# Two of eight message tiles of a step formed by POOL and ACT from rows repeated through DRAM, in a four-layer graph network on eight cores

## The chip, the cores and the metric

The kernel runs on all 8 cores of one Trainium2 chip. Each core takes 16 of the 128 graphs and works alone; nothing passes between cores. The metric is the time on the device, in microseconds, of the slowest core. PE is TensorE (PEld its weight loads), DVE is VectorE, ACT is ScalarE, POOL is GpSimd and SP is SyncE.

## The reference

Four layers run over 128 graphs of 64 nodes with 128 features, each followed by a residual and a layer norm:

```python
# layer 0, twice (l = 0, 1)
ai = h @ wi.T;  aj = h @ wj.T
m = relu(ai[:, :, None, :] + aj[:, None, :, :] + b1)
h = h + (adj[..., None] * (m @ w2.T + b2)).sum(axis=2)
# layer 1
pre = (h_self @ A1_i)[:, :, None, :] + (h_nb @ A1_j)[:, None, :, :] + A1_b
scores = relu(pre) @ A2_w + A2_b;   masked softmax;   relu(h_self + attn @ h_nb)
# layer 2
h = relu(hi[:, :, None, :] + hj[:, None, :, :] + b1)
out = (adj[..., None] * (layernorm(h @ W2 + b2) * gamma + beta)).sum(axis=2)
# layer 3
relu((D^-1/2 (A + I) D^-1/2 @ x) @ W.T + b)
```

The sum over j is taken ahead of the product with w2, so what is wanted of a message layer is, for each node i, the sum over j of adj[i, j] * relu(a[i] + b1 + c[j]) in 128 features.

## The kernel before

A core's 16 graphs are 8 pairs (`NU`). A message step `s` handles one pair: steps 0 to 7 are the first pass of layer 0, 8 to 15 the second, 16 to 23 the last part of layer 2, where the rows of the adjacency are divided by the standard deviations found earlier. Between steps 15 and 16 stand layer 1 and the part of layer 2 that finds those deviations. Layer 3 ends the program. The order on each engine is written out by hand, and semaphores (`near[...]` for the message steps) join the engines.

A step has eight form tiles, numbered by `k` (0 to 3) and `b` (0 or 1). A tile is 128 partitions (the 64 nodes j of two graphs) by 1024 columns (8 nodes i by 128 features). Its way is this:

- PE projects the pair (`near_project(s+2)`, L313 and L277, placed in step s at k = 2) into `a` for the nodes i and `c` for the nodes j. For the second pass it first turns `x` (`near_turn`).
- ACT copies `a` out (`near_copy_ac`, L415), then `c` with both signs. **A(n)** below is the moment at which the copy of `a` for step n starts.
- POOL adds b1 and splits the sum into three bf16 parts in five instructions (`near_split`, L505 to L511). SP writes them by six DMAs into a few rows of `spread` (`near_flatten`).
- PE repeats a row of `a` over the partitions with a product by 0/1 columns, into the PSUM tensor `wide` (`near_spread`, L339, two products per tile). DVE takes max(`wide`, -c) into `pairs` (`near_form`, L482).
- PE sums over j with the adjacency in windowed columns (`near_weigh`, L352), two tiles at a time, four times a step, all four into the one PSUM tensor `sums_b`. `near_weigh(s, k)` stands two values of k later in the order, in part in step s+1.
- ACT copies the sums out (`near_copy_r`, L440, four instructions), POOL folds them (`near_select`, L517 and L520), PE adds what max(., -c) left out and turns the result (`near_gather`), ACT copies it (`near_copy_rt`), PE multiplies by w2 (`near_output`), ACT copies that (`near_copy_o`, L452), and POOL joins it to the residual (`near_finish`).

The first `near_weigh` of a step starts `sums_b` anew, so it waits until ACT has copied the sums of the step before:

```python
if k == 0:
    ...
    after(pe, near["r_out"], s)
```

PE's order inside step s, by k, is: spread (k, 0), one `near_weigh`, spread (k, 1), and then `near_output(s-2)` at k = 0, `near_turn(s+2)` at k = 1 (steps 6 to 13), `near_project(s+2)` at k = 2, `near_gather(s-1)` at k = 3. POOL also makes masks for layer 1 in step 3 and 4 and the layer 3 adjacency in step 5 (L1121, L1124, L1127, L1133).

## Time and profile before

| what | us |
|---|---|
| time of three runs, median (lowest to highest) | 516.63 (516.43 to 517.03) |
| the profiled execution's own time | 515.63 |
| its span, slowest core (the eight: 511.5 to 513.8) | 513.8 |
| busy in the span: PE / DVE / ACT / POOL | 466.9 / 411.0 / 229.3 / 197.2 |
| POOL rows of a step: L505 / L517, mean | 0.625 / 0.733 |
| bytes moved by DMA in the whole span | 8.19 MB |

The message steps take the stretches from about 13 to 180 us and from 417 to 500 us, and PE and DVE are busy nine tenths of both. In the page's slices the DMA engines are idle from about 40 us on but for the parts of `a`. Busy time of PE is from modelled ends of pipelined products.

### The profile page before, as it was taken

How to read it: one execution, taken by the hardware profiler on the slowest of the kernel's cores; microseconds unless marked ns; L12 is line 12 of the kernel's file. 1: busy time of each engine (PE TensorE's matmuls, PEld its weight loads, DVE VectorE, ACT ScalarE, POOL GpSimd, SP SyncE). 2: the span in 40 equal slices, each digit the busy share in tenths (PEclk: the TensorE clock that was granted, in tenths of full speed). 3: DMA queues.
4: the chain of work that ended last, by engine and by line, in shares of the span. 5: the costliest groups of instructions: out<-in, count | busy, mean ns of one | idle time of the engine just before them, and what ended most of it. 6: DMA issues, size and time to landing. Idle time of an engine off the chain costs nothing.

```text
span 513.8 us, 7232 instructions; the slowest of 8 cores (511.5 to 513.8 us)
## 1 busy us (share of the span) xinstructions
PE 466.9 (91%) x2666; PEld 170.0 (33%) x2666; DVE 411.0 (80%) x413; ACT 229.3 (45%) x422; POOL 197.2 (38%) x302
## 2 busy tenths in 40 slices
PE   2998999999999978796899999999999998999983
PEld 1233333333333323132133333333343323333332
DVE  5799999999999899777798564578646269999986
ACT  2024222322233337556567666776767532322223
POOL 2243776446455276986002000000004115556541
PEclk9999999999999999978799999999999999999995
DMA  3720000000000000000000000000000000000001
GB/s 105 216 89 10 9 9 15 10 9 10 15 10 9 0 1 1 1 0 2 0 0 1 1 1 0 0 1 0 0 2 8 9 0 15 9 10 10 9 0 41
DMA packets 12490, 8.19 MB, mean 16 GB/s; under 512 B 10272, under 2 KB 11168, under 8 KB 12456
## 3 DMA queue, kind: packets, MB, share of 16 engines
q1 hardware_dynamic: 11672, 6.20, 4.5%
q0 software_dynamic: 352, 1.08, 0.7%
q10 hardware_dynamic: 432, 0.46, 0.3%
q8 instruction: 21, 0.34, 0.3%
q14 instruction: 13, 0.11, 0.1%
HBM read 4.85 MB, written 0.52 MB: 10 GB/s over the span
## 4 chain that ended last, share of the span: by engine, by line
PE 68%; DVE 15%; issue 7%; ACT 7%; DMA 2%; POOL 1%; ACTq 0%; POOLq 0%; DVEq 0%
PE wide L921 19%; PE wide L339 13%; PE sums_b L352 13%; DVE pairs L482 8%; PE sums_b L940 3%; PE side L940 3%; DVE pairs L718 3%; PE sums_b L746 3%; PE misc L277 2%; PE side L659 2%; ACT pool_tile L734 2%; ACT pool_tile L928 1%; PE misc L367 1%; DVE node L632 1%; DMA rows<-in_row_pack 1%
## 5 line engine op out<-in xcount | busy, mean ns | idle before, releaser
L482 DVE TENSOR_TENSOR pairs<-wide,c_neg 128x1024 f32<-128x1024 f32 x186 | 219.4, 1218 | 21.0 <-PE wide L339 19.7
L339 PE MATMUL wide<-spread,sel 128*128 128x512 bf16 x372 | 114.0, 391 | 12.3 <-DVE pairs L482 7.9
L921 PE MATMUL wide<-pairs,w 128*128 128x512 f32 x256 | 120.9, 608 | 0.0
L895 DVE TENSOR_TENSOR pairs<-p,q 128x2048 f32<-128x2048 f32 x32 | 72.9, 2286 | 45.1 <-PE wide L921 32.3
L352 PE MATMUL sums_b<-pairs,windows 128*32 128x512 f32 x768 | 102.9, 609 | 0.5 <-DVE pairs L482 0.3
L928 ACT ACTIVATE pool_tile<-wide,cols 128x1024 f32<-128x1024 f32 x64 | 71.0, 1115 | 45.3 <-PE wide L921 44.8
L921 PEld LDWEIGHTS wide<-pairs,w 128*128 128x128 f32 x256 | 46.0, 191 | 68.2 <-issue 63.2
L339 PEld LDWEIGHTS wide<-spread,sel 128*128 128x128 bf16 x372 | 25.1, 98 | 109.7 <-DVE pairs L482 77.1
L505 POOL TENSOR_TENSOR a_full<-a_sb,rows 128x128 f32<-128x128 f32 x23 | 14.4, 625 | 89.2 <-ACT a_sb L415 89.1
L729 POOL TENSOR_TENSOR pool_tile<-p,q 128x2048 f32<-128x2048 f32 x12 | 43.2, 3622 | 9.9 <-PE sums_b L746 5.8
L718 DVE TENSOR_TENSOR pairs<-p,wide 128x2048 f32<-128x2048 f32 x20 | 44.5, 2273 | 1.0 <-ACT wide L690 1.0
L440 ACT ACTIVATE r_sb<-sums_b,block_of 128x128 f32<-128x128 f32 x92 | 26.2, 368 | 32.2 <-PE sums_b L352 32.2
L963 POOL TENSOR_TENSOR weights<-inv_rows,adj_rows 128x512 f32<-128x512 f32 x2 | 2.6, 1283 | 89.2 <-DVE inv_rows L957 89.2
L415 ACT COPY a_sb<-misc 128x128 f32<-128x128 f32 x24 | 6.3, 264 | 65.6 <-PE misc L277 53.5
L906 ACT ACTIVATE pairs<-pairs 128x2048 f32<-128x2048 f32 x17 | 32.3, 1902 | 0.8 <-DVE pairs L895 0.8
L517 POOL TENSOR_TENSOR r_half<-r_sb 128x256 f32<-128x256 f32 x23 | 16.9, 733 | 37.1 <-ACT r_sb L440 37.0
L352 PEld LDWEIGHTS sums_b<-pairs,windows 128*32 128x32 f32 x768 | 15.6, 108 | 41.5 <-issue 30.9
L734 ACT ACTIVATE pool_tile<-pool_tile 128x2048 f32<-128x2048 f32 x12 | 22.9, 1906 | 2.9 <-POOL pool_tile L729 2.9
L545 POOL TENSOR_TENSOR x<-f_sums,o_sb 128x128 f32<-128x128 f32 x22 | 10.1, 459 | 36.5 <-ACT o_sb L452 35.9
L452 ACT COPY o_sb<-misc 128x128 f32<-128x128 f32 x22 | 5.8, 265 | 39.0 <-PE misc L374 39.0
L447 ACT COPY rt_sb<-misc 128x128 f32<-128x128 f32 x24 | 6.3, 263 | 36.3 <-PE misc L369 36.3
L900 DVE TENSOR_SCALAR pairs<-pairs 128x2048 f32<-128x2048 f32 x15 | 19.1, 1275 | 0.5
(184 smaller groups left out, 517.3 us busy)
## 6 DMA issues: line engine op xcount, KB each, us to landing
spread<-parts SPq DMA_DIRECT2D x142, 16.0 KB
w<-in_mats SPq DMA_DIRECT2D x1, 768.0 KB, 10.5
rows<-in_row_pack SPq DMA_DIRECT2D x1, 640.0 KB, 8.6
adj_rows<-in_adj_rows_d POOLq DMA_DIRECT2D x1, 512.0 KB, 5.3
adj_loops<-in_adj_diag POOLq DMA_DIRECT2D x1, 512.0 KB, 6.7
x<-in_x_nodes SPq DMA_DIRECT2D x1, 512.0 KB, 9.5
x_t<-in_x_feats SPq DMA_DIRECT2D x1, 384.0 KB, 7.8
adj_blocks<-in_adj_cross SPq DMA_DIRECT2D x1, 320.0 KB, 7.2
```

The lines of the kernel that those rows point to most:

```text
L339: m = nc.tensor.matmul(near_bank(s, k, b)[:, h * CH:(h + 1) * CH], sel[:, 2 * b + h, :], spread[:, s % 2, k * CH:(k + 1) * CH], start=True ...
L352: m = nc.tensor.matmul(near_sums[32 * q:32 * q + 32, :], windows[:, s % 4, q, 32 * k:32 * k + 32], pairs[:, pairs_slot(s, k), q * CH:(q + ...
L440: m = nc.scalar.activation(r_sb[:, e, :], near_sums[:, e * D:(e + 1) * D], ACT.Copy, scale=block_of[:, e:e + 1])
L482: nc.vector.tensor_tensor(pairs[:, pairs_slot(s, k), b * 2 * CH:(b + 1) * 2 * CH].rearrange("p (i d) -> p i d", d=D), near_bank(s, k, b)[: ...
L718: nc.vector.tensor_tensor(tile_out(forms[:, form_slot("l1", g, n), :]), a, c, ALU.max).then_inc(l1["formed"], 1)
L729: nc.gpsimd.tensor_tensor(tile_out(pool_tile[:, m % 2, :]), a, c, ALU.subtract).then_inc(l1["pooled"], 1)
L734: nc.scalar.activation(pool_tile[:, m % 2, :], pool_tile[:, m % 2, :], ACT.Relu).then_inc(l1["relued"], 1)
L895: nc.vector.tensor_tensor(tile_out(forms[:, form_slot("l2", tile), :]), a, c, ALU.add).then_inc(l2["formed"], 1)
L906: nc.scalar.activation(slot, slot, ACT.Relu).then_inc(l2["relued"], 1)
L921: m = nc.tensor.matmul(wide[h][:, c * CH:(c + 1) * CH], w[:, W2C, :], forms[:, form_slot("l2", tile), (2 * h + c) * CH:(2 * h + c + 1) * C ...
L928: nc.scalar.activation(squares[:, tile % 2, h, :], wide[h][:, :], ACT.Square, bias=cols[:, C_B2C:C_B2C + 1]) \
L940: m = nc.tensor.matmul(scores[g][32 * q:32 * q + 32, :], window_mean[:, 31 - t:63 - t], squares[:, tile % 2, q // 2, (q % 2) * CH:(q % 2 + ...
```

## The change

From step 2 on, the tiles (k = 1, b = 1) and (k = 3, b = 1) no longer pass PE and DVE. POOL's `a + b1` (now kept for two steps, `a_full[:, s % 2]`) is written to DRAM by two DMAs (`near_keep`), and four DMAs read it back, each row repeated over 64 partitions, into two of four buffers `a_wide` (`near_widen`, 1 MB a step). POOL adds c (`near_add`, 128x1024), ACT rectifies in place (`near_rectify`), PE sums from there. The steps' split is shared: POOL three instructions (`near_full`, `near_rest`, `near_low`), ACT two (`near_high`, `near_mid`); steps 0, 1, 16 and 17 still use `near_split`. The correction in `near_gather` leaves out the columns of POOL's tiles. Two PSUM buffers are taken in turn (`near_wide`). The term with beta in layer 2 is put into `xs2` ahead (`add_beta`). Buffers are shared to make room. The core of the diff:

```diff
+def near_by_pool(s, k, b):
+    return s >= 2 and b == 1 and k % 2 == 1
...
         def near_spread(pe, s, k, b):
-            n = 8 * s + 2 * k + b
+            if near_by_pool(s, k, b):
+                return
+            n = NEAR_DVE.index((s, k, b))
...
         def near_weigh(pe, s, k):
-            pe.wait_ge(near["maxed"], 8 * s + 2 * k + 2)
+            pe.wait_ge(near["maxed"], maxed_through(s, k))
+            if near_by_pool(s, k, 1):
+                pe.wait_ge(near["rectified"], added_through(s, k))
...
         def near_act_out(act, s):
-            if s - 2 >= (NEAR_L0 if l2b(s) else 0):
+            done = s - 2 >= (NEAR_L0 if l2b(s) else 0)
+            if done:
                 near_copy_rt(act, s - 2)
+            near_rectify(act, s, 1)
+            if done:
                 near_copy_o(act, s - 2)
...
+        def near_act_parts(act, s):
+            last = NEAR if l2b(s) else NEAR_L0
+            if s + 2 < last:
+                near_high(act, s + 2)
+            near_rectify(act, s, 3)
+            if s + 2 < last:
+                near_mid(act, s + 2)
...
+        def near_add(g_eng, s, k):
+            m, slot = NEAR_POOL.index((s, k, 1)), near_slot(s, k, 1)
+            g_eng.wait_ge(widened[slot], 32 * (m // WIDE_SLOTS + 1))
+            g_eng.wait_ge(near["c_out"], s + 1)
...
+            if s in (NEAR_L0, NEAR_L0 + 1):
+                g_eng.wait_ge(l2["scored"], NG * TILES - 1 + slot // 2)
+            nc.gpsimd.tensor_tensor(near_pooled[:, slot, :].rearrange("p (i d) -> p i d", d=D),
+                                    a_wide[slot].rearrange("p (i d) -> p i d", d=D),
+                                    c_pos[:, s % 4, 1, :].unsqueeze(1).to_broadcast([P, 8, D]), ALU.add) \
+                .then_inc(near["added"], 1)
...
         def near_pool(g_eng, s):
             first, last = (NEAR_L0, NEAR) if l2b(s) else (0, NEAR_L0)
+            near_add(g_eng, s, 1)
+            if first + 2 <= s + 1 < last:
+                near_low(g_eng, s + 1)
             if s - 2 >= first:
                 near_finish(g_eng, s - 2)
             if s - 1 >= first:
                 near_select(g_eng, s - 1)
             if s + 2 < last:
-                near_split(g_eng, s + 2)
+                near_full(g_eng, s + 2)
+            near_add(g_eng, s, 3)
+            if s + 2 < last:
+                near_rest(g_eng, s + 2)
...
+        def near_keep(sp, s):
+            sp.wait_ge(near["split"], 5 * s + 1)
+            after(sp, near["added"], added_through(s - 4))
+            for par in range(2):
+                sp.dma_start(a_kept[s % 4, par], a_full[N + par::2, s % 2, :]).then_inc(kept[s % 2], 16)
...
+        def near_widen(sp, s):
+            sp.wait_ge(kept[s % 2], 32 * (s // 2))
+            for k in (1, 3):
+                for par in range(2):
+                    rows_of = a_kept[s % 4, par].rearrange("(q k i) d -> k q (i d)", q=2, k=4)[k]
+                    sp.dma_start(a_wide[slot][par * N:(par + 1) * N, :].rearrange("p (q c) -> p q c", q=2),
+                                 rows_of.unsqueeze(0).to_broadcast([N, 2, CH])).then_inc(widened[slot], 16)
...
         def near_sp(sp, s):
-            after(sp, near["spreaded"], 8 * (s - 1))
+            after(sp, near["spreaded"], maxed_through(s - 2))
+            if s >= 2:
+                near_keep(sp, s)
             for part in range(PARTS if s > 0 else PARTS - 1):
+                if part == PARTS - 1 and s >= 2:
+                    near_widen(sp, s)
                 near_flatten(sp, s, part, flat[s % 2])
```

On POOL, one step of the first pass, from the first instruction after the copy of `a`. Before (`a_full` to `parts` is the split, `f_sums` and `x` are `near_finish`, `r_half` and `r_own` are `near_select`):

```order
L505 TENSOR_TENSOR a_full<-a_sb,rows 128x128
L506 TENSOR_TENSOR parts<-a_sb,rows 128x128
L508 TENSOR_TENSOR a_rest<-a_full,parts 128x128
L509 TENSOR_TENSOR parts<-a_full,parts 128x128
L511 TENSOR_TENSOR parts<-a_rest,parts 128x128
L560 TENSOR_SCALAR f_sums<-rows,node 128x128
L564 TENSOR_TENSOR f_sums<-f_sums,x 128x128
L545 TENSOR_TENSOR x<-f_sums,o_sb 128x128
L517 TENSOR_TENSOR r_half<-r_sb 128x256
L520 TENSOR_TENSOR r_own<-r_half 128x128
```

And the same stretch of POOL now, with line numbers of the changed kernel (`pool_tile` holds POOL's tiles, `room` is three of the four `a_wide` buffers):

```order
L567 TENSOR_TENSOR a_full<-a_sb,rows 128x128
L623 TENSOR_TENSOR pool_tile<-room,c_pos 128x1024
L580 TENSOR_TENSOR a_rest<-a_full,parts 128x128
L623 TENSOR_TENSOR pool_tile<-room,c_pos 128x1024
L589 TENSOR_TENSOR parts<-a_rest,parts 128x128
L683 TENSOR_SCALAR f_sums<-rows,node 128x128
L687 TENSOR_TENSOR f_sums<-f_sums,x 128x128
L668 TENSOR_TENSOR x<-f_sums,o_sb 128x128
L640 TENSOR_TENSOR r_half<-r_sb 128x256
L643 TENSOR_TENSOR r_own<-r_half 128x128
```

Two instructions of the split have left for ACT, and the adds of tiles (s, 3, 1) and (s+1, 1, 1) stand between `a_full` of step s+2 and whatever follows it.

On ACT, one step of the second pass. Before (`rt_sb` and `o_sb` belong to step s-2, `r_sb` to step s-1, `xt_near` to `c_pos` to step s+2):

```order
L447 COPY rt_sb<-misc 128x128
L452 COPY o_sb<-misc 128x128
L440 ACTIVATE r_sb<-sums_b,block_of 128x128 x4
L410 COPY xt_near<-misc 128x128
L415 COPY a_sb<-misc 128x128
L419 ACTIVATE c_neg<-misc 128x256
L420 COPY c_pos<-misc 128x256
L432 COPY windows<-adj_blocks 128x16x8
```

And now:

```order
L500 COPY rt_sb<-misc 128x128
L634 ACTIVATE pool_tile<-pool_tile 128x1024
L505 COPY o_sb<-misc 128x128
L493 ACTIVATE r_sb<-sums_b,block_of 128x128 x4
L462 COPY xt_near<-misc 128x128
L467 COPY a_sb<-misc 128x128
L472 ACTIVATE c_neg<-misc 128x256
L473 COPY c_pos<-misc 128x256
L485 COPY windows<-adj_blocks 128x16x8
L576 CAST parts<-a_full 128x128
L634 ACTIVATE pool_tile<-pool_tile 128x1024
L585 CAST parts<-a_rest 128x128
```

The rectifying of tile (s, 1, 1) stands ahead of the copy of the sums (`r_sb`), and that of (s, 3, 1) behind the copies for step s+2.

## Rows read from the trace of the kernel before

**Rows 1.** The view of stretches: busy us by engine, granted clock, DMA share, GB/s.

```profile
100.00:120.00 20.00, 19.69 (x138) 7.40 (x134) 18.59 (x17) 5.67 (x22) 9.80 (x22) 1.00 0.05 11
```

**Rows 2.** Groups by form, 40 to 165 us: count, busy us, mean ns, idle before.

```profile
L482 DVE TENSOR_TENSOR pairs<-wide,c_neg 128x1024 f32<-128x1024 f32 x99 | 116.5, 1219 | 7.6 <-PE wide L339 6.8
```

**Rows 3.** The chain that ended last, one piece of it: start, us, what.

```profile
103.03 0.54 PE wide L339 x2
```

**Rows 4.** The timeline, one step: start us, us, engine, line, operation, idle before and releaser.

```profile
110.80 1.14 ACT L440 ACTIVATE r_sb<-sums_b,block_of 128x128 f32<-128x128 f32 x4 [1.19 <-PE sums_b L352]
...
112.07 0.17 PEld L352 LDWEIGHTS sums_b<-pairs,windows 128*32 128x32 f32 x8 [0.42 <-issue]
...
114.54 0.27 ACT L415 COPY a_sb<-misc 128x128 f32<-128x128 f32 x1 [2.45 <-PE misc L277]
...
114.88 0.46 POOL L505 TENSOR_TENSOR a_full<-a_sb,rows 128x128 f32<-128x128 f32 x1 [1.60 <-ACT a_sb L415]
...
115.30 0.46 POOL L506 TENSOR_TENSOR parts<-a_sb,rows 128x128 bf16<-128x128 f32 x1
```

**Rows 5.** The timeline of POOL, 56 to 100 us.

```profile
56.43 2.78 POOL L1121 TENSOR_SCALAR xs<-adj_rows 128x1024 f32<-128x1024 f32 x1
...
59.29 1.05 POOL L1124 TENSOR_SCALAR mask<-xs 128x1024 f32<-128x1024 f32 x1
...
66.66 2.77 POOL L1127 TENSOR_SCALAR fill<-xs 128x1024 f32<-128x1024 f32 x1
...
76.65 2.38 POOL L1133 TENSOR_TENSOR adj_loops<-adj_loops,ident 128x1024 f32<-128x1024 f32 x1
```

**Rows 6.** The page, costliest groups.

```profile
L729 POOL TENSOR_TENSOR pool_tile<-p,q 128x2048 f32<-128x2048 f32 x12 | 43.2, 3622 | 9.9 <-PE sums_b L746 5.8
...
L734 ACT ACTIVATE pool_tile<-pool_tile 128x2048 f32<-128x2048 f32 x12 | 22.9, 1906 | 2.9 <-POOL pool_tile L729 2.9
...
L517 POOL TENSOR_TENSOR r_half<-r_sb 128x256 f32<-128x256 f32 x23 | 16.9, 733 | 37.1 <-ACT r_sb L440 37.0
```

**Rows 7.** The timeline near 395 us.

```profile
393.74 1.90 ACT L906 ACTIVATE pairs<-pairs 128x2048 f32<-128x2048 f32 x1
...
395.53 0.26 ACT L415 COPY a_sb<-misc 128x128 f32<-128x128 f32 x1
...
395.63 2.29 DVE L895 TENSOR_TENSOR pairs<-p,q 128x2048 f32<-128x2048 f32 x1 [2.08 <-PE wide L921]
...
395.86 2.38 POOL L505 TENSOR_TENSOR a_full<-a_sb,rows 128x128 f32<-128x128 f32 x1 [6.24 <-ACT a_sb L415]
```

**Rows 8.** The timeline: the copies of `a` for steps 4, 15, 19, 23; first L718.

```profile
42.20 0.27 ACT L415 COPY a_sb<-misc 128x128 f32<-128x128 f32 x1 [2.60 <-PE misc L277]
...
155.01 0.27 ACT L415 COPY a_sb<-misc 128x128 f32<-128x128 f32 x1 [2.45 <-PE misc L277]
...
181.20 4.47 DVE L718 TENSOR_TENSOR pairs<-p,wide 128x2048 f32<-128x2048 f32 x2
...
430.53 0.27 ACT L415 COPY a_sb<-misc 128x128 f32<-128x128 f32 x1 [3.62 <-PE misc L277]
...
471.97 0.27 ACT L415 COPY a_sb<-misc 128x128 f32<-128x128 f32 x1 [2.60 <-PE misc L277]
```

**Rows 9.** The timeline: staging of x ahead of layer 1.

```profile
163.51 1.65 ACT L645 ACTIVATE xs<-x,node 128x128 f32<-128x128 f32 x4 [0.96 <-DVE node L632]
```

**Rows 10.** The timeline: the weights of layer 2's second half.

```profile
429.54 1.29 POOL L963 TENSOR_TENSOR weights<-inv_rows,adj_rows 128x512 f32<-128x512 f32 x1 [5.54 <-DVE inv_rows L957]
```

**Rows 11.** The view of stretches, 26 to 28 us, and the page's DMA issues.

```profile
26.00:28.00 2.00, 1.55 (x12) 0.27 (x10) 2.00 (x3) 0.00 (x0) 0.00 (x0) 1.00 1.00 385
...
adj_rows<-in_adj_rows_d POOLq DMA_DIRECT2D x1, 512.0 KB, 5.3
```

**Rows 12.** The view of stretches, 215 to 225 us.

```profile
215.00:220.00 5.00, 2.39 (x56) 0.86 (x48) 4.88 (x5) 3.72 (x4) 3.11 (x2) 0.92 0.01 3
...
220.00:225.00 5.00, 4.77 (x24) 0.75 (x24) 4.63 (x4) 3.74 (x3) 5.00 (x3) 0.50 0.00 0
```

More of the change, by code:

```diff
@@ L116, in group_of, with maxed_through, added_through @@
     return [u in units for units in norm_groups(n)].index(True)
+def near_by_pool(s, k, b):
+    return s >= 2 and b == 1 and k % 2 == 1
+NEAR_TILES = [(s, k, b) for s in range(NEAR) for k in range(4) for b in range(2)]
+NEAR_DVE = [tile for tile in NEAR_TILES if not near_by_pool(*tile)]
+NEAR_POOL = [tile for tile in NEAR_TILES if near_by_pool(*tile)]
+WIDE_SLOTS = 4
+def maxed_through(s, k=3):
+    return sum(tile[:2] <= (s, k) for tile in NEAR_DVE)
+def added_through(s, k=3):
+    return sum(tile[:2] <= (s, k) for tile in NEAR_POOL)
 def after(eng, semaphore, count):
@@ L351, in near_weigh @@
             for q in range(4):
+                if near_by_pool(s, k, q // 2):
+                    tile = near_pooled[:, near_slot(s, k, 1), (q % 2) * CH:(q % 2 + 1) * CH]
+                else:
+                    tile = pairs[:, pairs_slot(s, k), q * CH:(q + 1) * CH]
                 m = nc.tensor.matmul(near_sums[32 * q:32 * q + 32, :], windows[:, s % 4, q, 32 * k:32 * k + 32],
-                                     pairs[:, pairs_slot(s, k), q * CH:(q + 1) * CH], start=(k == 0), stop=(k == 3))
+                                     tile, start=(k == 0), stop=(k == 3))
             m.then_inc(near["weighted"], 1)
@@ L499, in near_split @@
                 eng.wait_ge(flat[s % 2], flat_count(s - 2))
-            if s == 2:
-                eng.wait_ge(flat_low, 32)
-            b1 = rows[:, R_B1L2 if l2b(s) else R_B1[s // NU], :]
+                eng.wait_ge(kept[s % 2], 32 * ((s - 2) // 2))
             high, mid, low = (parts[:, s % 2, n, :] for n in range(PARTS))
-            a = a_sb[:, s % 2, :]
-            unit.tensor_tensor(a_full[:, :], a, b1, ALU.add).then_inc(near["split"], 1)
-            unit.tensor_tensor(high, a, b1, ALU.add).then_inc(near["split"], 1)
+            a, full = a_sb[:, s % 2, :], a_full[:, s % 2, :]
@@ L507, in near_split @@
+            unit.tensor_tensor(full, a, near_b1(s), ALU.add).then_inc(near["split"], 1)
+            unit.tensor_tensor(high, a, near_b1(s), ALU.add).then_inc(near["split"], 1)
             eng.wait_ge(near["split"], 5 * s + 2)
-            unit.tensor_tensor(a_rest[:, :], a_full[:, :], high, ALU.subtract).then_inc(near["split"], 1)
-            unit.tensor_tensor(mid, a_full[:, :], high, ALU.subtract).then_inc(near["split"], 1)
+            unit.tensor_tensor(a_rest[:, :], full, high, ALU.subtract).then_inc(near["split"], 1)
@@ L513, in near_select, with near_rectify @@
+        def near_rectify(act, s, k):
+            if not near_by_pool(s, k, 1):
+                return
+            slot = near_pooled[:, near_slot(s, k, 1), :]
+            act.wait_ge(near["added"], added_through(s, k))
+            nc.scalar.activation(slot, slot, ACT.Relu).then_inc(near["rectified"], 1)
         def near_select(g_eng, s):
```

133 lines of the change are left out of this document (101 added, 32 removed).

## Prediction

> **What bounds the kernel now.** I read the page first, for the share of each engine, then the view of stretches, then one step in the timeline, and last the chain of waits. In a typical stretch of message steps PE is busy 19.69 of 20 us and DVE 18.59, while ACT has 5.67 and POOL 9.80 [rows 1]. A step takes 10.1 us: eight DVE forms of 1.22 us are 9.8 of it [rows 2], and PE is as full. The two alternate and neither gives way alone. ACT and POOL wait for them: ACT's copy of the sums sat idle 1.19 us ahead, POOL's first instruction of the split 1.60 us [rows 4].
>
> One detail decides this forecast. PE's first summing product of a step may start only once ACT has copied the sums of the step before. In the row that copy ends at 110.80 + 1.14 = 111.94, and PE's weight load for the product starts at 112.07 [rows 4]. It fits, with 0.13 us to spare.
>
> **What the change takes away.** From step 2 on, 22 steps lose two DVE forms (44 x 1.22 = 53.7 us of DVE) and two pairs of spreading products, 0.54 us each in the chain [rows 3]. If nothing else ended last, PE would set the step at 10.1 - 2 x 0.54 = 9.0 us. Two forms fewer in DVE's 9.8 us leave 7.3, so DVE is out of the way.
>
> **What it adds, one by one.** POOL adds: the trace holds one instruction of the same shape, an f32 add of 128x1024 with the second operand repeated over the middle dimension, 2.38 us [rows 5]. Nearest otherwise is the 128x2048 form of layer 1, 3.62 us, half of which is 1.81 [rows 6]; there both operands are repeated. I take 2.38 and keep 1.81 to 2.78 (the slowest POOL row of this size [rows 5]) as ends. The Trainium skill (GPSIMD Engine Reference, Performance versus the Vector engine) has a POOL add of two f32 inputs of 2048 columns at 4497 ns, an estimate of 2.25 us for 1024, nearer to the row that I take; by it the step below would be 0.26 us shorter. ACT rectifies: 1906 ns for 2048 columns [rows 6] and 0.27 for 128 [rows 4] give 0.855 us per 1000 columns and 1.03 us for 1024. Back to back, ACT starts the next instruction 0.11 us before the end of the last (393.74 + 1.90 against 395.53 [rows 7]). ACT's two more small copies lie in idle time. POOL's busy time of a step is 4.9 us [rows 1], less two split instructions of 0.46, plus 4.76, so 8.7 us: it would fit alone.
>
> **The wait that it makes.** By the order, POOL takes after `a_full` of step n: add (n-2, 3, 1), `a_rest`, add (n-1, 1, 1). ACT rectifies that second tile ahead of copying o and the sums of step n-2, and PE's first product of step n-1 waits for those sums; the projection for step n+1 stands behind that product, and the copy of `a` for n+1 comes from it. So a loop closes once a step. From A(n), the start of the copy of `a`:
>
> - to POOL's `a_full` 114.88 - 114.54 = 0.34, and to the next POOL instruction 115.30 - 114.88 = 0.42 [rows 4];
> - add 2.38, `a_rest` 0.42, add 2.38;
> - handing to ACT 0.07 (114.88 less the copy's end at 114.81 [rows 4]), rectify 1.03 - 0.11, copy of o 0.27 - 0.11, copy of the sums 1.14;
> - handing to PE 0.07, and from the load of the summing product to the next A, 114.54 - 112.07 = 2.47 [rows 4].
>
> The sum is 10.77 us, against 10.1 now. The shorter PE and the shorter DVE wait inside it; nobody gains. Queued behind the waiting product on PE are the second spread, the projection and all of k = 3; behind the rectifying on ACT stand the copy of the sums and the copy of `a`.
>
> **The sum over the program.**
>
> - First steps: DMAs for step 2 are issued while the last weights load, and the third part of `a` is behind the wait for the rows from DRAM. I put A(4) 0.7 us later (0 to 2).
> - A(4) to A(15), 11 steps: now 155.01 - 42.20 = 112.8 [rows 8]. After: 11 x 10.77 = 118.5, and the masks and the adjacency of layer 3 (2.78 + 1.05 + 2.77 + 2.38 = 9.0 [rows 5]) stand between `a_rest` and the second add, in the loop; before, idle time took them. 127.5, so +14.7.
> - Entry to layer 1: ACT stages x (1.65 us, at 163.51, A(15) + 8.5 [rows 8, 9]) behind the rectifying of (14, 3, 1). Second add done at A(15) + 5.94, sums copied + 8.23, POOL's select (0.73 [rows 6] and one of 0.46 as in [rows 4]) to 9.5, add to 11.9, rectify to 13.0: 4.5 later. The fourth linear copy waits in the same way for (15, 3, 1), 4.5 us behind its place, of which the PE work that has gone (four spreads) and its stalls take some 2.6. Together +6.4 until the first form of layer 1, now at 181.20 [rows 8].
> - Layer 1 and the middle of layer 2: 0. `add_beta` gives POOL 16 small instructions where it is idle.
> - Entry to steps 16 to 23: POOL's weights (1.29 us at 429.54 [rows 10]) wait for DVE's last reciprocal, some 0.8 earlier with a form less, at 428.7. Behind them now: add 2.38, rectify 0.92, copy of the sums 1.14, two handings 0.14, PE 2.47. A(19) is 437.0, now 430.53: +6.5. Before, the weights held up nobody.
> - A(19) to A(23): 4 x 10.77 = 43.1 against 471.97 - 430.53 = 41.4 [rows 8]: +1.6. The tail gives 0.8 more, and a spread less among the last tiles of layer 2 -0.5.
> - PE's clock: after a stretch with PE busy 2.39 of 5 us the granted clock was 0.50 for the next 5 us (1.2 of 2.4 GHz) [rows 12]. PE will idle some 5 us at both entries and in steps 3 to 5. I add 1.0.
>
> That is 0.7 + 14.7 + 6.4 + 6.5 + 1.6 + 0.3 + 1.0 = 31.2. The profiled execution took 515.63, so 546.8; the median of the runs is 1.0 above it: 548.
>
> **The port.** When DVE ran a two-input SBUF form of 2.29 us, a POOL add of 128 columns begun 0.23 us later took 2.38 instead of 0.46 [rows 7]. The message forms read one input from PSUM, and beside them L1133 and its neighbours ran at full pace, so the adds should not stop DVE, nor the reverse. The Trainium skill (SBUF — State Buffer, Who interferes with whom) says the same: a DVE instruction with one SBUF input does not contend. Only `add_beta` meets the two-input forms; each of its 16 may wait up to 2.4 us, in idle time of over 100 us.
>
> **Rivals.**
>
> 1. POOL's add runs at the pace of layer 1's form, 1.81 us. The loop is then 9.6 us, 15 loops shed 1.14 each, the two entries 2.3: 548 - 19 = 529. For it: 12 rows of 3.62. Against it: the one row of the very shape.
> 2. PE sets the pace, as the change intends: 22 x 1.08 = 23.8 less, 493. It needs the loop under 9.0 us, so adds of 1.5 us or less, or the copies of the sums to come free of the rectifying; the order speaks against both. The loop is neutral at 10.1, adds of 2.05.
> 3. The megabyte comes late. Rows are needed about 12.9 us after A(n) (one loop and 2.1), and SP, with 12 issues, can ask for them from about 5 and has asked by 7. At 385 GB/s [rows 11] they land 2.7 us on; at 512 KB in 5.3 us [rows 11] 10.6 on, with the third part of `a` behind them at 19 or 20. A step would grow by up to 3.5 us, 570 to 620. All cores drew the first rate together at the start, so I hold to that.
>
> **Chances and range.** The forecast 0.66 (own range 536 to 560: an add 0.15 off either way is 5 us, the entries 4, the clock 3), rival 1 0.13, rival 2 0.10, rival 3 0.09, and 0.02 for within 0.2% of now, which is about what a measurement of this kernel can tell. Faster by over 0.2%: rival 2 and a little of rival 1, 0.12; slower 0.86. The range takes in rival 1 and stops short of rivals 2 and 3: 521 to 566.
>
> **What would show it.** A(n) spaced 10.8 us in steps 8 to 14 and 13 to 15 us in steps 4 to 7; PE idle ahead of the first summing product of a step, released by ACT's `r_sb`; DVE idle 3 us a step; POOL's add at 2.4 us with nothing idle between `a_full` and the second add; `widened` never the last releaser. The forecast is wrong if `r_sb` starts as soon as PE has summed, if POOL waits for DMA ahead of the add, or if A(n) are 9 us apart.

## The result and the profile after

| | before | changed |
|---|---|---|
| time, median of the runs | 516.63 us | 576.87 us (571.52 to 579.91, 4 runs) |
| the profiled execution's own time | 515.63 us | 579.91 us |
| its span, slowest core | 513.8 us | 577.6 us |
| spans of the eight cores | 511.5 to 513.8 us | 559.5 to 577.6 us |

The ratio of the changed kernel to the one before is 1.115, with a 95% interval of 1.104 to 1.127. Executions that were slowed on the chip at a lower granted clock, such as one of 565.04 us of the kernel before, are left out of all times and ratios here. The forecast was 548 us in a range of 521 to 566. The direction was right, and the time lies 29 us above the forecast and outside the range.

The page of the changed kernel, first its busy times, then the groups (count, busy us, mean ns, idle before and what ended it) and the DMA issues (count, KB, us to landing):

```profile
PE 468.3 (81%) x2578; PEld 166.8 (29%) x2578; DVE 362.1 (63%) x369; ACT 279.3 (48%) x506; POOL 291.4 (50%) x306
...
L550 DVE TENSOR_TENSOR pairs<-wide,c_neg 128x1024 f32<-128x1024 f32 x143 | 172.8, 1222 | 130.3 <-PE wide L377 129.0
L400 PE MATMUL sums_b<-pairs,windows 128*32 128x512 f32 x592 | 111.2, 664 | 28.7 <-ACT r_sb L493 26.7
...
L377 PE MATMUL wide<-spread,sel 128*128 128x512 bf16 x286 | 94.3, 418 | 29.2 <-DMA spread<-parts 27.5
...
L634 ACT ACTIVATE pool_tile<-pool_tile 128x1024 f32<-128x1024 f32 x44 | 46.6, 1059 | 92.1 <-POOL pool_tile L623 92.1
L623 POOL TENSOR_TENSOR pool_tile<-room,c_pos 128x1024 f32<-128x1024 f32 x33 | 77.7, 2357 | 18.9 <-PE sums_b L1106 13.6
...
room<-a_kept SPq DMA_DIRECT2D x66, 256.0 KB, 5.7
```

The forms still take 1222 ns each (1219 before [rows 2]), and DVE now idles 130 us ahead of them. POOL's add takes 2357 ns and ACT's rectifying 1059, as forecast. PE waits for two things. One was in the forecast: ACT's `r_sb`, 26.7 us. The other had a price only in rival 3: the DMA that fills `spread`, 27.5 us.

A step in which no transfer is late, in the timeline (start us, us, what, idle before and releaser):

```profile
119.77 0.27 ACT L467 COPY a_sb<-misc 128x128 f32<-128x128 f32 x1 [2.45 <-PE misc L307]
120.12 0.46 POOL L567 TENSOR_TENSOR a_full<-a_sb,rows 128x128 f32<-128x128 f32 x1 [1.60 <-ACT a_sb L467]
120.53 2.37 POOL L623 TENSOR_TENSOR pool_tile<-a_last,c_pos 128x1024 f32<-128x1024 f32 x1
122.86 0.43 POOL L580 TENSOR_TENSOR a_rest<-a_full,parts 128x128 f32<-128x128 f32 x1
123.25 2.36 POOL L623 TENSOR_TENSOR pool_tile<-room,c_pos 128x1024 f32<-128x1024 f32 x1
125.64 1.06 ACT L634 ACTIVATE pool_tile<-pool_tile 128x1024 f32<-128x1024 f32 x1 [1.30 <-POOL pool_tile L623]
126.61 0.25 ACT L505 COPY o_sb<-misc 128x128 f32<-128x128 f32 x1
126.75 1.16 ACT L493 ACTIVATE r_sb<-sums_b,block_of 128x128 f32<-128x128 f32 x4
128.05 1.06 PE L400 MATMUL sums_b<-pairs,windows 128*32 128x512 f32 x8 [0.32 <-ACT r_sb L493]
130.51 0.27 ACT L467 COPY a_sb<-misc 128x128 f32<-128x128 f32 x1 [2.45 <-PE misc L307]
```

This is the forecast loop, link by link: 10.74 us from one copy of `a` to the next, where the working gave 10.77. Nothing stands idle between `a_full` and the end of `r_sb` but the handings. What the forecast lacked is in the step that follows:

```profile
128.03 2.39 SPq L742 DMA_DIRECT2D spread<-parts  x2
```
```profile
136.28 1.03 PE L377 MATMUL wide<-spread,sel 128*128 128x512 bf16 x2 [3.50 <-DMA spread<-parts]
...
137.25 1.94 PE L400 MATMUL sums_b<-pairs,windows 128*32 128x512 f32 x8
```

SP issued the low part of `a` behind four widening transfers. PE got it 8.2 us later and had idled 3.50 us. The next summing products then took 1.94 us instead of the 1.06 of the step before. That step took 16.2 us, 5.5 more than its neighbour.

### The profile page after: what moved, and what is told of

Its sections match the earlier page's. It is cut to its first block, busy times and chain, and to the rows that moved or that the text cites. A ratio compares the mean times of both kernels' runs of the same rounds, so it can differ in the third digit from the quotient of the medians.

```text
span 577.6 us, 7366 instructions; the slowest of 8 cores (559.5 to 577.6 us)
## 1 busy us (share of the span) xinstructions
PE 468.3 (81%) x2578; PEld 166.8 (29%) x2578; DVE 362.1 (63%) x369; ACT 279.3 (48%) x506; POOL 291.4 (50%) x306
## 4 chain that ended last, share of the span: by engine, by line
PE 40%; ACT 10%; POOL 8%; issue 7%; DMA 4%; SPq 2%; DVE 2%; POOLq 0%; ACTq 0%; DVEq 0%
PE wide L1087 17%; POOL pool_tile L623 5%; PE sums_b L400 4%; DMA spread<-parts 4%; PE sums_b L1106 3%; PE side L1106 3%; PE sums_b L910 3%; PE wide L377 2%; ACT pool_tile L898 2%; PE side L821 2%; ACT r_sb L493 2%; ACT pool_tile L1094 1%; SPq L763 1%; PE side L910 1%; POOL r_half L640 1%
## 5 line engine op out<-in xcount | busy, mean ns | idle before, releaser
L550 DVE TENSOR_TENSOR pairs<-wide,c_neg 128x1024 f32<-128x1024 f32 x143 | 172.8, 1222 | 130.3 <-PE wide L377 129.0
L400 PE MATMUL sums_b<-pairs,windows 128*32 128x512 f32 x592 | 111.2, 664 | 28.7 <-ACT r_sb L493 26.7
L377 PE MATMUL wide<-spread,sel 128*128 128x512 bf16 x286 | 94.3, 418 | 29.2 <-DMA spread<-parts 27.5
L634 ACT ACTIVATE pool_tile<-pool_tile 128x1024 f32<-128x1024 f32 x44 | 46.6, 1059 | 92.1 <-POOL pool_tile L623 92.1
L623 POOL TENSOR_TENSOR pool_tile<-room,c_pos 128x1024 f32<-128x1024 f32 x33 | 77.7, 2357 | 18.9 <-PE sums_b L1106 13.6
L377 PEld LDWEIGHTS wide<-spread,sel 128*128 128x128 bf16 x286 | 21.2, 103 | 98.5 <-DVE pairs L550 37.4
L400 PE MATMUL sums_b<-pool_tile,windows 128*32 128x512 f32 x176 | 48.8, 635 | 0.0
L493 ACT ACTIVATE r_sb<-sums_b,block_of 128x128 f32<-128x128 f32 x92 | 26.4, 374 | 16.3 <-PE sums_b L400 16.3
L567 POOL TENSOR_TENSOR a_full<-a_sb,rows 128x128 f32<-128x128 f32 x20 | 9.2, 458 | 47.2 <-ACT a_sb L467 47.2
L717 POOL TENSOR_SCALAR f_sums<-rows,node 128x128 f32<-128x128 f32 x8 | 12.4, 1550 | 29.5 <-PE side L816 28.9
L623 POOL TENSOR_TENSOR pool_tile<-a_last,c_pos 128x1024 f32<-128x1024 f32 x11 | 26.0, 2360 | 0.0
```

The lines of the kernel that those rows point to most:

```text
L377: m = nc.tensor.matmul(near_bank(s, k, b)[:, h * CH:(h + 1) * CH], sel[:, 2 * b + h, :], spread[:, s % 2, k * CH:(k + 1) * CH], start=True ...
L400: m = nc.tensor.matmul(near_sums[32 * q:32 * q + 32, :], windows[:, s % 4, q, 32 * k:32 * k + 32], tile, start=(k == 0), stop=(k == 3))
L493: m = nc.scalar.activation(r_sb[:, e, :], near_sums[:, e * D:(e + 1) * D], ACT.Copy, scale=block_of[:, e:e + 1])
L550: nc.vector.tensor_tensor(pairs[:, pairs_slot(s, k), b * 2 * CH:(b + 1) * 2 * CH].rearrange("p (i d) -> p i d", d=D), near_bank(s, k, b)[: ...
L623: nc.gpsimd.tensor_tensor(near_pooled[:, slot, :].rearrange("p (i d) -> p i d", d=D), a_wide[slot].rearrange("p (i d) -> p i d", d=D), c_p ...
L634: nc.scalar.activation(slot, slot, ACT.Relu).then_inc(near["rectified"], 1)
```

## The experiments

The theory after the result was this. The loop of 10.74 us is what the change costs where nothing else is late. On top of it come late transfers, and stretches in which PE runs at half clock after a gap. The rival was that the loop is not the cause, but transfers, SP's issues or ACT's order. The diffs are against the changed kernel.

**thin.** The transfers nearly without their bytes.

```diff
+                reached = N if s in (2, 3) else 8
...
-                    sp.dma_start(a_wide[slot][par * N:(par + 1) * N, :].rearrange("p (q c) -> p q c", q=2),
-                                 rows_of.unsqueeze(0).to_broadcast([N, 2, CH])).then_inc(widened[slot], 16)
+                    sp.dma_start(a_wide[slot][par * N:par * N + reached, :].rearrange("p (q c) -> p q c", q=2),
+                                 rows_of.unsqueeze(0).to_broadcast([reached, 2, CH])).then_inc(widened[slot], 16)
```

> The changed kernel, but from step 4 on each row is repeated over 8 of the 64 partitions instead of 64 (the other partitions keep old rows, so the sums of POOL's tiles are not those wanted). The issues, the waits and every instruction of the engines stay; the 1 MB per step falls to 128 KB. Theory D (the loop of 10.8 us as predicted, and on top of it the lateness of transfers that stand in line with the megabyte): A(n) spaced 10.7 to 10.8 in steps 8 to 15 with no longer ones, the flattened rows landing about 2 to 3 us after their issue, in all 545 to 552. Theory L (the loop is longer for another reason, such as SP's issues, ACT's order or the clock): 565 to 578, as the changed kernel.

Measured 564.35 us (ratio 1.093, 1.092 to 1.095), between the two expectations and nearer to the second. From A(8) to A(15), and again from A(20) on, every step takes 10.72 or 10.73 us. So late transfers are 12.5 us of the changed kernel's time, and the loop stands when they are gone. Steps 2 and 3 keep their full transfers in this run, and A(4) is as late as in the changed kernel. The other 16 us above the forecast have to be something else. The view of stretches (us busy by engine and count, granted clock, DMA share, GB/s) and rows of one step of thin show two places:

```profile
60.00:77.00 17.00, 11.55 (x73) 4.20 (x71) 8.38 (x7) 4.88 (x14) 12.34 (x12) 0.80 0.07 16
...
118.00:150.00 32.00, 27.85 (x189) 9.71 (x189) 21.85 (x19) 15.10 (x45) 26.03 (x31) 1.00 0.10 25
...
192.00:197.00 5.00, 0.32 (x3) 0.06 (x1) 1.43 (x2) 2.60 (x5) 5.00 (x3) 0.93 0.01 2
197.00:202.00 5.00, 5.00 (x20) 2.44 (x21) 1.23 (x1) 0.59 (x1) 1.02 (x3) 0.50 0.01 3
```
```profile
64.37 2.78 POOL L1288 TENSOR_SCALAR xs<-adj_rows 128x1024 f32<-128x1024 f32 x1
67.24 1.04 POOL L1291 TENSOR_SCALAR mask<-xs 128x1024 f32<-128x1024 f32 x1
68.26 2.33 POOL L623 TENSOR_TENSOR pool_tile<-room,c_pos 128x1024 f32<-128x1024 f32 x1
...
73.02 1.94 PE L400 MATMUL sums_b<-pairs,windows 128*32 128x512 f32 x8 [5.07 <-ACT r_sb L493]
...
77.24 0.27 ACT L467 COPY a_sb<-misc 128x128 f32<-128x128 f32 x1 [4.36 <-PE misc L307]
```

The masks stand in the loop, as forecast, ahead of the second add. The step from A(5) at 60.88 to A(6) at 77.24 takes 16.36 us, where 10.72 + 2.78 + 1.04 would be 14.54. The missing 1.8 us is the clock. PE waited 5.07 us for the longer loop, its granted clock fell, and from its first summing product to the copy of `a` it then took 4.22 us (73.02 to 77.24) instead of the 2.46 of the undisturbed step above (128.05 to 130.51). The next two steps have 2.2 and 1.3 us over their own such sums, and the same stretch of PE is 2.0 and 1.4 us longer in them: 5.1 of the 5.3 us of the three steps. Ahead of layer 1, PE did 0.32 us of work in 5, and the next 5 us ran wholly at 0.50 (1.2 of 2.4 GHz).

**low_first.** The order in SP's queue.

```diff
-                if part == PARTS - 1 and s >= 2:
-                    near_widen(sp, s)
                 near_flatten(sp, s, part, flat[s % 2])
+            if s >= 2:
+                near_widen(sp, s)
```

> The changed kernel with SP's four widening issues behind the two of the low part instead of ahead of them. Theory Q (the late low part is what the spreads wait for, by its place in the line): the low part lands 2 to 3 us after its issue, the spreads no longer wait for DMA, POOL gets its rows in time, 548 to 555. Theory B (the megabyte is simply too slow beside the other cores): the wait moves to POOL's add, which then waits for room<-a_kept, and the time stays within 1% of the changed kernel or gets longer, 570 to 590.

574.45 us (ratio 1.114, 1.109 to 1.118), 2.4 us from the changed kernel: theory Q fell, theory B held. PE no longer waits for `spread`, and POOL waits for its rows instead. The waits for DMA from 44 to 200 us (in all, times, longest), of this run and then of the changed kernel:

```profile
POOL pool_tile L623 <- DMA room<-a_kept: 8.5, 6, 3.4
```
```profile
PE wide L377 <- DMA spread<-parts: 11.4, 4, 4.4
```

**own_rows and own_2k.** Other data in the same transfers. The diff is that of own_2k. In own_rows the packets came out as 4 KB and half as many, so "the same" in its expectation does not hold of packets, and own_2k was run for that.

```diff
+                    own = x_nodes.rearrange("(z p) u d -> p z (u d)", z=2)[:, :, par * CH:(par + 1) * CH]
                     sp.dma_start(a_wide[slot][par * N:(par + 1) * N, :].rearrange("p (q c) -> p q c", q=2),
-                                 rows_of.unsqueeze(0).to_broadcast([N, 2, CH])).then_inc(widened[slot], 16)
+                                 own).then_inc(widened[slot], 16)
```

> The changed kernel, where the four widening transfers of a step read 512 KB of the core's own node features twice, every 2 KB packet from an address of its own, instead of the same rows of the scratch 64 times over (POOL's tiles are not those wanted). Bytes, packets, issues and waits are the same. Theory Bytes (the packets are slow because 8 cores draw a megabyte each per step): the time stays at 572 to 582, and the packets of 2 KB keep a mean near 140 ns. Theory Address (reading the same address 64 times is what makes them slow): they fall to the 84 ns that such packets take in the kernel before, and the time comes near the thin run, 562 to 567.

> As own_rows (the widening transfers read the core's own node features, each address once or twice, POOL's tiles are not those wanted), but with the two halves of a row from places apart, so that the packets are of 2 KB again, as many as in the changed kernel, where own_rows had half as many of 4 KB. own_rows took 16 us off the changed kernel, which either of two things can have done. Theory Address (64 reads of one address are slow): own_2k is like own_rows, 558 to 564. Theory Packet (512 packets of 2 KB a step are slower and hold up the small ones more than 256 of 4 KB): like the changed kernel, 570 to 580.

561.18 and 562.21 us (ratios 1.088, 1.084 to 1.091, and 1.089, 1.087 to 1.091). As many bytes as in the changed kernel are read, and nearly all waits for DMA are gone: steps of 10.7 us from step 8 on. The size of a packet makes no clear difference. The 84 ns expected for packets of 2 KB did not come: over the eight cores those of own_2k take 135 ns in the median and in the mean, and those of the changed kernel 108 in the median, but 140 in the mean. The rate tells more. Four stretches of 1 us, the first of own_2k, the others of the changed kernel:

```profile
136.00:137.00 1.00, 1.00 (x9) 0.16 (x9) 0.94 (x1) 0.01 (x1) 0.92 (x2) 1.00 1.04 250
```
```profile
129.00:130.00 1.00, 1.00 (x12) 0.69 (x10) 0.30 (x1) 0.00 (x0) 0.26 (x1) 1.00 0.98 84
130.00:131.00 1.00, 1.00 (x14) 0.40 (x15) 0.92 (x1) 0.49 (x3) 0.14 (x1) 1.00 1.04 82
133.00:134.00 1.00, 0.00 (x0) 0.00 (x0) 0.00 (x0) 0.34 (x1) 1.00 (x3) 1.00 1.07 310
```

At the same DMA share near 1.0 the changed kernel moves 82 to 84 GB/s for some microseconds and then 310, where own_2k moves 216 to 311 in every microsecond near full share from 100 to 180 us. From 90 to 190 us a transfer lands after 4.1 us there and 6.7 here.

**copies, copies8 and own_repeat.** Is it the repeated address, or the fresh scratch?

```diff
-                sp.dma_start(a_kept[s % 4, par], a_full[N + par::2, s % 2, :]).then_inc(kept[s % 2], 16)
+                sp.dma_start(a_kept[s % 4, par * COPIES:(par + 1) * COPIES].rearrange("c p d -> p c d"),
+                             a_full[N + par::2, s % 2, :].unsqueeze(1).to_broadcast([N // 2, COPIES, D])) \
+                    .then_inc(kept[s % 2], 16)
...
+                for q in range(2):
+                    rows_of = a_kept[s % 4].rearrange("g (q k i) d -> q k g (i d)", q=2, k=4)[q, k]
+                    sp.dma_start(a_wide[slot][:, q * CH:(q + 1) * CH],
+                                 rows_of.unsqueeze(1).to_broadcast([2 * COPIES, N // COPIES, CH])) \
+                        .then_inc(widened[slot], 16)
```

> The changed kernel, all of its computation, but the rows are written to DRAM in four copies by the same two transfers (128 KB a step instead of 32), and each is read back for a quarter of the partitions, so that an address is read 16 times instead of 64. As many issues, bytes and packets of 2 KB are read as before. own_rows and own_2k, which read other data at addresses of their own, had steps of 10.7 us and 561 to 562. Theory Address (the repeats of one address are what slows them): most of that comes back, 560 to 568, hardly a wait for spread left in steps 8 to 15. Rival (it was the scratch itself, just written, or the wait for the write, that was slow): 570 to 580.

> As the run copies (all of the computation, each row of the scratch in copies), but eight copies instead of four, read back by groups of 8 partitions. In copies the packets of 2 KB were fast (84 ns in the median), yet the DMA share stood at 0.5 while they ran, which is what half of the engines gives; its outermost count was 8. Here it is 16. Theory Address: with 16 engines at work and each reading a copy of its own, the rate is that of own_2k, 230 to 250 GB/s, few waits for spread are left, 560 to 568. Rival (freshly written scratch is slow to read in any layout, and the copies' writes come on top): 572 to 600.

> As own_2k (the widening transfers read the core's own node features, which were in DRAM before the start; POOL's tiles are not those wanted), but each transfer reads two rows of 2 KB 64 times over, as the changed kernel does with its scratch. Bytes, packets, engines, issues and waits are those of the changed kernel; only the data is not freshly written. Theory Address: the repeats alone slow the reads, stretches at a DMA share near 1.0 with 80 to 110 GB/s appear, as in the changed kernel, and the time is 570 to 580. Rival (the fresh scratch is what is slow): like own_2k, 230 to 250 GB/s while they run, 559 to 565.

copies took 600.10 us, worse than the changed kernel, and both its expectations missed. A row in the middle of its transfers shows why:

```profile
135.00:136.00 1.00, 1.00 (x9) 0.50 (x5) 0.12 (x1) 0.00 (x0) 0.45 (x1) 1.00 0.53 201
```

The share is 0.53 where the changed kernel has 1.0 (and 0.78 at most in any microsecond from 70 to 200 us), which reads as half of the DMA engines standing still. The Trainium skill (DMA: Bandwidth & Descriptors, Why a DMA increments its semaphore by 16 and not by 1) says that a transfer runs on the largest number of engines up to 16 that divides the slowest dimension of both sides. That is 8 here, and this row agrees. copies8 has 16 there. It has stretches such as the one below, and it takes 571.96 us (1.106 to 1.110), 5 us under the changed kernel and at the near end of what its rival had (572 to 600); it writes 256 KB a step besides.

```profile
131.00:132.00 1.00, 1.00 (x10) 0.23 (x3) 0.26 (x1) 0.00 (x0) 0.79 (x2) 1.00 1.07 299
```

own_repeat answers the question. It reads old input data, each address 64 times, and took 592.51 and 594.72 us, more than the 570 to 580 expected. The slow stretches are there, and worse:

```profile
107.00:108.00 1.00, 1.00 (x8) 0.00 (x0) 0.41 (x1) 0.00 (x0) 0.58 (x2) 0.50 1.08 92
```

So 64 reads of one address are slow without fresh data. Whether it is the one address, or that all reads of a transfer fall on a few KB, was not separated. It stays open why the input's rows are worse than the scratch's, and why copies8 doesn't reach own_2k: its repeats, its writes or the fresh data. That the eight cores disturb each other in this is only argued.

**sums_first and thin_sums.** The loop cut.

```diff
                 near_copy_rt(act, s - 2)
-            near_rectify(act, s, 1)
...
                 near_copy_r(act, s - 1)
+            near_rectify(act, s, 1)
```

> The changed kernel with ACT's rectifying of tile (s, 1, 1) behind the copy of the sums of step s-1 instead of ahead of it. Theory Loop (the loop over POOL's second add sets the undisturbed step): an undisturbed step falls from 10.7 to between 9.0 and 9.7 us (PE's own work 9.0, POOL's 8.7 to 9.5), 14 to 20 such steps give 12 to 25 us, so 550 to 565. Rival (transfers set the pace now): steps become no shorter on the mean, only POOL and PE wait more for DMA, 570 to 578.

> The thin run (rows repeated over 8 partitions from step 4 on) and the rectifying of (s, 1, 1) behind the copy of the sums, together. Theory (transfers and loops add up: thin took 12.5 us off, sums_first 17): undisturbed steps at 10.35 us, set by the next loop, copy of a, POOL's first add, rectifying of (s-2, 3, 1), cast, copy of rt, PE's output product to the next projection; no step above 10.4 from step 8 on, no time at half clock there, and 543 to 550 in all. Rival (the order of sums_first gained only by easing the transfers): 555 to 564.

557.82 us (1.079 to 1.086) and 543.87 us (1.052 to 1.056). Two instructions in another order give 19.1 us, and 20.5 where the transfers are thin. So the loop is the cause of a large part, and its rival fell. Yet the undisturbed step only came down to 10.35 us, not to the 9.0 to 9.7 first expected. One step of thin_sums:

```profile
128.97 0.27 ACT L467 COPY a_sb<-misc 128x128 f32<-128x128 f32 x1 [1.50 <-PE misc L307]
...
132.12 1.06 ACT L633 ACTIVATE pool_tile<-pool_tile 128x1024 f32<-128x1024 f32 x1 [1.95 <-POOL pool_tile L622]
...
133.09 0.28 ACT L584 CAST parts<-a_rest 128x128 bf16<-128x128 f32 x1
133.28 0.26 ACT L500 COPY rt_sb<-misc 128x128 f32<-128x128 f32 x1
133.59 0.49 PE L426 MATMUL misc<-w,rt_sb 128*128 128x128 f32 x2 [0.38 <-ACT rt_sb L500]
...
139.32 0.27 ACT L467 COPY a_sb<-misc 128x128 f32<-128x128 f32 x1 [1.50 <-PE misc L307]
```

A second loop stood 0.4 us behind the first: POOL's first add, ACT's rectifying of the other tile, a cast, the copy of `rt`, and PE's output product, with 5.7 us from that product to the next A. More than half of the 20.5 us (11.5) is in the steps with masks, since the masks now hold up the step far less. In thin_sums they take 10.7, 12.3 and 12.0 us, in thin 16.4, 15.7 and 14.4, and the clock stays up (the first of them here, the other two read 1.00 as well):

```profile
62.00:74.00 12.00, 10.67 (x80) 3.56 (x76) 8.87 (x8) 5.82 (x18) 10.92 (x10) 1.00 0.09 22
```

**after_late.** POOL's tiles from step 4 on.

```diff
-    return s >= 2 and b == 1 and k % 2 == 1
+    return s >= 4 and b == 1 and k % 2 == 1
```

> The changed kernel with POOL's tiles from step 4 on instead of step 2. The start was forecast at 0.7 us (0 to 2) and came to 6.9. Theory (the rows of step 2 and the low part behind them wait among the loads of weights and inputs): A(4) at 41 to 43 us instead of 49.1, and 6 to 8 us less in all, 569 to 572 where the changed kernel has 577. Rival (the first such step costs that anywhere): the loss moves to steps 4 and 5, within 2 us of the changed kernel.

567.73 us (1.095 to 1.104), and A(4) at 43.13 us instead of 49.10. The time is 9.1 us less, a little more than the 6 to 8 expected, so the loss of the start does not move to the later steps. In the changed kernel PE waits there 6 us for the low part, which SP issued behind the rows of step 2; that the loads still coming in are what makes it so late fits this but was not tested apart.

```profile
39.87 1.03 PE L377 MATMUL wide<-spread,sel 128*128 128x512 bf16 x2 [6.25 <-DMA spread<-parts]
```

**split_only.** No tile for POOL, no transfers.

> The changed kernel with no tile given to POOL: all eight tiles of a step by PE and DVE, nothing kept or widened through DRAM. What is left of the change: the sharing of the split between POOL and ACT, the two PSUM buffers taken in turn, beta put into xs2 ahead. Theory: none of this costs anything where POOL and ACT have room, 514 to 519 (ratio 0.996 to 1.004). Rival: the casts on ACT or the later low part make the rows late, 520 to 530.

515.31 us (0.997 to 0.999). The shared split, the two PSUM buffers in turn and `add_beta` cost nothing; a step takes 10.07 us instead of 10.12. The whole loss belongs to POOL's tiles and their transfers.

**One tile instead of two: one_tile, one_thin, tile2, tile2_late, best, best8.**

```diff
-    return s >= 2 and b == 1 and k % 2 == 1
+    return s >= 2 and (k, b) == (1, 1)                                          # one_tile
+    return s >= 2 and (k, b) == (2, 1)                                          # tile2
+    return (4 <= s < NEAR_L0 or s >= NEAR_L0 + 2) and (k, b) == (2, 1)          # best, best8
...
                 near_full(g_eng, s + 2)
-            near_add(g_eng, s, 3)
-            if s + 2 < last:
                 near_rest(g_eng, s + 2)
+                near_low(g_eng, s + 2)
```

> The changed kernel with one tile of eight given to POOL instead of two: (s, 1, 1) only. So the transfers fall to 512 KB a step, POOL adds once a step, its split (full, rest, low) stands ahead of the add, ACT rectifies behind the copy of the sums, and the widening is issued behind the low part. Theory (both loops over POOL's and ACT's added work are cut, PE sets the pace with one spread less, 10.1 - 0.54 = 9.6 us): steps of 9.6 to 9.7 us, 22 x 0.5 = 11 us less than before, a loss of up to 6 us at the start where step 2 waits for its rows: 505 to 513. Rival (half the transfers still come late beside the other cores, or a wait for them stops PE in some steps and the granted clock falls behind it): 518 to 535.

> As one_tile, but from step 6 on each row is repeated over 8 of 64 partitions (POOL's tiles of those steps are not those wanted). It tells what the remaining 512 KB a step cost. Theory: with half the bytes they are in time, the difference to one_tile is under 2 us. Rival (contention at any size): 3 to 8 us faster than one_tile.

> As one_tile, but the tile given to POOL is (s, 2, 1) instead of (s, 1, 1). In one_tile the step took 10.26 us, since the spread that had gone was one of the two that PE did while ACT copied the sums: PE then waited 0.66 us for r_sb. Theory (that cover is what counts): with the spread gone from between the first summing product and the projection, PE no longer waits for r_sb, the step is 9.6 to 9.7, 22 x 0.6 = 13 us under one_tile: 508 to 514. Rival (PE's own work is 10.1 whatever goes, since the gaps move elsewhere; or transfers): steps of 10.1 to 10.3, 519 to 526.

> As tile2, but POOL gets a tile from step 4 on instead of step 2, so that nothing is read back through DRAM while the weights and inputs still load. Theory: steps 2 and 3 go as in the kernel before, at most 1 us apart from tile2, since one_tile already reached step 4 at 40.8 us against 42.2 before: 507 to 515. Rival (the start still costs): 2 to 5 us faster than tile2.

> What the runs point to, put together: one tile of eight, (s, 2, 1), in steps 4 to 15 and 18 to 23 only, and the rows in four copies. tile2_late had undisturbed steps of 9.92 against 10.12 before, lost some 3 us to POOL's waits for its rows in steps 6 to 12, and 3.4 us in steps 16 to 19. Theory: both losses go, 18 steps gain 0.2 us each: 511 to 515, ratio 0.990 to 0.998. Rival (the reads still come late, or the copies' writes cost as much): 516 to 520.

> As the run best, with eight copies instead of four, so that 16 engines read. In best POOL waited for its rows 22 us in 8 times (44 to 170 us). Theory: these waits go, steps of 9.9 us from 8 on, 511 to 515, ratio 0.990 to 0.998. Rival (the wait is not of the rate but of the place in SP's line): 516 to 521.

Measured 523.99 us (one_tile, 1.014 to 1.021), 524.05 (one_thin, 1.013 to 1.018), 522.13 (tile2, 1.009 to 1.014), 520.40 (tile2_late, 1.007 to 1.011), 518.78 (best, 1.001 to 1.007) and 516.26 (best8, ratio 0.9993, 0.998 to 1.001). All but one_thin compute the whole; all have the rectifying behind the copy of the sums and the widening behind the low part, tile2_late and the two behind it start at step 4, and best and best8 have four and eight copies of the rows. one_tile and one_thin take the same time, so at 512 KB a step the bytes cost nothing in all, as its theory had it. With one tile the loops through POOL no longer set the step, and still no step is at the 9.6 us that one spread less would give: 10.26 us in one_tile, 9.92 to 9.93 in the others, against 10.12 before. In one_tile PE waits for the copy of the sums, here in one_thin:

```profile
144.92 1.14 ACT L495 ACTIVATE r_sb<-sums_b,block_of 128x128 f32<-128x128 f32 x4 [1.19 <-PE sums_b L400]
144.95 0.59 PE L377 MATMUL wide<-spread,sel 128*128 128x512 bf16 x2
...
146.21 1.06 PE L400 MATMUL sums_b<-pairs,windows 128*32 128x512 f32 x8 [0.66 <-ACT r_sb L495]
```

By the order before, two spreads stood there while ACT copied, and PE's load followed the end of the copy by 0.13 us [rows 4]. The tile that went took one of them with it, and 0.54 us of work became 0.66 us of waiting. tile2 takes a spread from another place and has 9.92. Its trace, and then that of the kernel before, show where the 0.54 us went:

```profile
471.50 0.38 PE L414 MATMUL misc<-ident,r_own 128*128 128x128 f32 x2
...
472.31 0.59 PE L377 MATMUL wide<-spread,sel 128*128 128x512 bf16 x2
...
477.42 0.17 PEld L400 LDWEIGHTS sums_b<-pairs,windows 128*32 128x32 f32 x8 [0.42 <-issue]
...
479.56 0.27 ACT L469 COPY a_sb<-misc 128x128 f32<-128x128 f32 x1 [1.31 <-PE misc L307]
```
```profile
106.28 0.55 PE L367 MATMUL misc<-adj_blocks,c_pos 128*128 128x64 f32 x4
...
106.95 0.59 PE L339 MATMUL wide<-spread,sel 128*128 128x512 bf16 x2
```

From the load of the first summing product to the copy of `a` it is 2.14 us instead of 2.47, so the spread that went gave 0.33. From the first product of `near_gather` to the spread behind it, it is 0.81 us instead of 0.67, since the correction that leaves out POOL's columns takes two more products: 0.14 is spent again. The rest of the step is as before, to 0.01 us. Both come out of the traces and no run took them apart.

best8 gains 0.2 us in most steps and gives it back in the mask steps (10.3 and 11.1), in waits of POOL for its rows and at the entry to layer 1, where A(16) comes 2.3 us later behind A(15) than before. It equals the kernel before. No version with a tile on POOL beats it by what can be measured.

## Why the prediction was right or wrong

The terms of its sum, against the same differences in the traces of the changed kernel and of thin (us). The traced execution of the changed kernel is the slowest of its four, 3.0 us above the median, so the last two columns lie 15.5 us apart and the medians 12.5.

| term | forecast | changed | thin |
|---|---|---|---|
| A(4) later | 0.7 | 6.9 | 6.7 |
| A(4) to A(15) | 14.7 | 34.1 | 20.7 |
| A(15) to first form of layer 1 | 6.4 | 11.1 | 10.2 |
| layer 1, middle of layer 2 | 0 | 0.9 | 0.9 |
| A(16) to A(19) | 6.5 | 7.5 | 7.5 |
| A(19) to A(23) | 1.6 | 2.6 | 2.6 |
| tail | 0.3 | 0.8 | -0.2 |
| clock, named apart | 1.0 | in the rows above | in the rows above |
| sum | 31.2 | 63.9 | 48.4 |

Over the forecast's sum, 31.2, the changed kernel's trace has 32.7 us more: 6.2 at the start, 19.4 from A(4) to A(15), 4.7 at the entry to layer 1 and 3.4 in the other rows, less the 1.0 that the forecast had named apart. So the steps that failed are three: the transfers, put at next to nothing, the start, and PE's clock.

- **What bounds, what goes away: partly right.** PE and DVE alternate, and both idle now. But "PE would set the step at 10.1 - 2 x 0.54" is seen in no version: one spread less gave 0.2 us at best and cost 0.14 where it had covered a copy. The "0.13 us to spare" of the forecast was next to nothing: where PE did wait for that copy (one_thin, thin), its load came 0.11 or 0.12 us behind the copy's end. Rival 2 and its 493 us needed both spreads at their full price; two tiles without the loops were not run.
- **The cost of the added work: right.** Add 2.36 us (2.38 taken), rectifying 1.06 (1.03). DVE's forms and POOL's adds did not slow each other (the part on the port), so rival 1, with adds of 1.81, fell.
- **The wait that it makes: right.** 10.74 us against 10.77, with the releasers named. In thin it holds in every step from 8 to 14, in the changed kernel in three of the seven, where no transfer is late. sums_first showed it by taking it away.
- **First steps: wrong.** The step "I put A(4) 0.7 us later (0 to 2)" was mis-sized, 6.9. It counted the issues and not that the rows and the low part would land late. The line of the low part behind the rows was named there, and its price was not worked out.
- **A(4) to A(15): the loop and the masks right, two terms missing.** 11 x 10.72 + 9.0 makes 126.9, and thin takes 133.5. Of the rest 5.3 stand in the mask steps, 5.1 of them the clock, and 1.3 in the step from A(4) to A(5), longer than its neighbours before, too. The other 13.4 of the changed kernel's 146.9 are late transfers and the half clock behind them.
- **Entries: the mechanism right, the size short.** The chain into steps 16 to 23 came as forecast: POOL's weights, add, rectifying, copy of the sums. But the first summing product of thin there reads

```profile
472.31 1.94 PE L400 MATMUL sums_b<-pairs,windows 128*32 128x512 f32 x8 [6.89 <-ACT r_sb L493]
...
476.56 0.27 ACT L467 COPY a_sb<-misc 128x128 f32<-128x128 f32 x1 [4.40 <-PE misc L307]
```

  and A(19) came 4.25 us behind that product, where a step at full clock takes 2.46: 1.8 more. The entry to layer 1 has a stretch at 0.50 too.
- **PE's clock: too small by a factor of about seven.** "I add 1.0" named the right places. Priced by the rows of thin it is 5.1 in the mask steps, 1.8 between A(18) and A(19) and, at the entry to layer 1, a part of the 3.8 that thin has over the forecast.
- **Rival 3: it happened together with the forecast, not in its place.** Its range of 570 to 620 held the time. It had 0.09, on the argument that all cores had drawn 385 GB/s at the start [rows 11]. Those reads took each address once, and these take it 64 times, so the row was not one of the same kind. The page of the kernel before had one that was nearer, a load that repeats one packed row over all 128 partitions, with its KB and its us to landing:

```profile
rows<-in_row_pack SPq DMA_DIRECT2D x1, 640.0 KB, 8.6
```

  By that pace, which it kept beside other loads, a megabyte takes an estimated 14 us, more than a step. The forecast should have allowed the loop and the late rows to add up.
- **What would show it.** A(n) 10.7 us apart in three of the seven steps from 8 to 14, and 11.5 to 16.3 in the others; 12.1 to 16.6 in steps 4 to 7 and not 13 to 15; PE waiting for `r_sb`, and DVE's idle time, as said. "`widened` never the last releaser" fell, by one wait of 4.7 us ahead of A(4) and one of 0.4 us behind it, and more so what was not listed at all: the low part, last in SP's line, became PE's releaser.

## What to carry to other kernels

Where work moves to an engine off the critical path, write down the loop through its queue in both directions, and the second one behind it, before crediting what the busy engines shed: here two loops stood 0.4 us apart, and extra work on the helper (the masks) that was free before went into the loop at full price. A spread, a copy or a product that runs while another engine finishes is cover; taking it away turned it into a wait here. Price a transfer by a row with the same pattern of addresses and of outer counts, and every gap of PE by what it does at half clock afterwards, not by the gap alone.
